# The end of a transformer layer: order of work and buffers of the last five row tiles

**Profile.** How to read it: one execution, slowest core, us unless ns; L and a number is a source line. 1 busy time by engine, 2 the same in 40 slices (tenths; PEclk the granted TensorE clock), 3 DMA queues, 4 the chain that set the end, 5 groups by cost and what they waited for, 6 DMA issues and landing times.

```text
span 362.3 us, 5485 instructions; the slowest of 8 cores (359.1 to 362.3 us)
## 1 busy us (share of the span) xinstructions
PE 336.6 (93%) x1770; PEld 166.1 (46%) x1802; DVE 198.7 (55%) x366; ACT 110.8 (31%) x213; POOL 85.0 (23%) x49
## 2 busy tenths in 40 slices
PE   6699999999998999899999999999999999999462
PEld 6564455544443444344455444444444544444120
DVE  1526877620633433202365587877878786866721
ACT  1314434431000000431364333454344344443300
POOL 8100000000000000000220253445535343555522
PEclk9989999999999999999999999999999999999666
DMA  5999999905100000240441555567865656663341
GB/s 137 194 216 235 252 230 256 224 8 176 57 3 0 0 2 0 48 131 0 99 52 58 109 119 156 129 140 186 166 179 123 167 124 131 162 174 88 89 146 58
DMA packets 46636, 43.68 MB, mean 121 GB/s; under 512 B 36112, under 2 KB 36112, under 8 KB 46608
## 3 DMA queue, kind: packets, MB, share of 16 engines
q1 hardware_dynamic: 42304, 34.94, 37.6%
q0 software_dynamic: 4304, 8.39, 13.6%
HBM read 31.52 MB, written 8.39 MB: 110 GB/s over the span
## 4 chain that ended last, share of the span: by engine, by line
PE 83%; DVE 4%; DMA 4%; issue 3%; ACT 3%; POOLq 1%; SPq 0%; DVEq 0%; ACTq 0%
PE psF L291 25%; PE psF L361 16%; PE psF L377 14%; PE psBF L388 12%; PE psBF L344 7%; PE psF L309 6%; DMA xbuf<-x 3%; PE psBF L275 2%; ACT xn L608 1%; DVE st L517 1%; ACT xqf L580 1%; PE psF L317 1%; DMA xqT<-xq 1%; DVE st L496 1%; POOLq L183 1%
## 5 line engine op out<-in xcount | busy, mean ns | idle before, releaser
L260 POOL TENSOR_TENSOR x1b<-x,bb_sb 128x1024 f32<-128x1024 f32 x16 | 37.6, 2349 | 171.9 <-DVE x L491 171.9
L388 PE MATMUL psBF<-wqt_sb,xqT 128*128 128x512 bf16 x254 | 62.7, 402 | 8.5 <-DVE t L510 4.9
L361 PE MATMUL psF<-xnT,QT 128*128 128x512 bf16 (+3 forms) x316 | 61.2, 347 | 0.2
L377 PE MATMUL psF<-Vt,AT_sb 128*128 128x512 bf16 x263 | 60.2, 379 | 0.4
L291 PE MATMUL psF<-wv_sb,xnT 128*128 128x512 bf16 x202 | 46.4, 379 | 0.3
L388 PEld LDWEIGHTS psBF<-wqt_sb,xqT 128*128 128x128 bf16 x256 | 26.2, 103 | 42.7 <-issue 15.9
L590 ACT ACTIVATE A_sb<-psF,st 128x1024 bf16<-128x1024 f32 (+7 forms) x24 | 20.5, 859 | 82.0 <-DVE st L460 80.2
L361 PEld LDWEIGHTS psF<-xnT,QT 128*128 128x128 bf16 x320 | 30.2, 98 | 30.5
L266 POOL TENSOR_TENSOR outf<-t,x1b 128x1024 f32<-128x1024 f32 x16 | 37.6, 2350 | 27.7 <-DVE t L510 27.7
L377 PEld LDWEIGHTS psF<-Vt,AT_sb 128*128 128x128 bf16 x272 | 26.1, 98 | 29.4
L456 DVE TENSOR_REDUCE st<-psF 128x1 f32<-128x1024 f32 (+7 forms) x24 | 21.5, 911 | 23.5 <-PE psF L361 13.0
(11 more groups left out here) (47 smaller groups left out, 274.2 us busy)
## 6 DMA issues: line engine op xcount, KB each, us to landing
xbuf<-x SPq DMA_DIRECT2D x16, 512.0 KB, 12.8
xr<-x SPq DMA_DIRECT2D x16, 512.0 KB, 4.5
y<-outf SPq DMA_DIRECT2D x16, 512.0 KB, 3.3
wv_sb<-wv POOLq DMA_DIRECT2D x4, 512.0 KB, 17.3
wqT_sb<-wqT POOLq DMA_DIRECT2D x4, 512.0 KB, 46.4
wkT_sb<-wkT POOLq DMA_DIRECT2D x4, 512.0 KB, 51.8
wqt_sb<-wqt POOLq DMA_DIRECT2D x1, 2048.0 KB, 9.6
wsb_sb<-wsb SPq DMA_DIRECT2D x1, 512.0 KB, 19.8
```

The costliest lines, as they stand in the source:

```text
L260: g.tensor_add(x1b[h % 4][:], x1[h % 2][:], bb[:]).then_inc(sem["s_x1b"], 1)
L361: ins = te.matmul(psS[k][:, b:b + n], QT[:, kc * S + ti * 128: kc * S + (ti + 1) * 128], xnT[:, c0:c0 + n], start=(kc == 0), stop=(kc == K ...
L377: ins = te.matmul(psMM[:, sl * 512:(sl + 1) * 512], AT_sb[h % 2][:, jj, :], Vt[:, jj * D + sl * 512: jj * D + (sl + 1) * 512], start=(jj = ...
L388: ins = te.matmul(psFF[:, sl * 512:(sl + 1) * 512], xqT[j % 2][:, kc, :], wqt[:, kc * D + sl * 512: kc * D + (sl + 1) * 512], start=(kc == ...
```

**Starting point.**

| what | value |
|---|---|
| median of 3 runs | 365.45 us (365.39 to 365.61) |
| profiled execution | 364.22 us, span of its slowest core 362.3 us (all cores 359.1 to 362.3) |
| TensorE, matmuls busy | 336.6 us, 93% of the span |
| VectorE busy | 198.7 us, 55% |
| one half of line 491 (residual) or 510 (scale out), VectorE | 747 ns |
| line 517 (row maximum of 1024), VectorE | 1220 ns |
| line 580 (scale 1024), ScalarE | 1148 ns |
| line 266 (add 1024), GpSimd | 2350 ns |
| chain that ended last, from 285 us: line 388 / 377 / 361 | 21.6% / 15.2% / 13.2% |

**Reference program.**

```
x = x + softmax(causal(Q K^T / 32)) V      with Q, K, V from layernorm(x)
h = layernorm(x)
s = max(|h|, per row) / 127                x_q = round(h / s)
x = x + (x_q @ weight_q^T) * s * weight_scale + bias
```

**Patch.** Behind the last scores the loop is unrolled by hand. TensorE does the first half of the feed-forward of tile 11, then the value products of tiles 14 and 15 one behind the other, then the second half of 11, then 12 and 13. Tiles 14 and 15 are transposed by TensorE (eight transposes each) and copied out by ScalarE, in place of the DMA. VectorE's steps are written in a new order. The intermediate rows of tile 15 go to buffers that are dead by then (A_sb, AT_sb, xr), and the scaled output alternates between two buffers. The last tile's final addition moves from GpSimd to VectorE, in two halves with a store each. Lines of the diff, cut:

```
+LATE = NT - LAG - 1
+NTP = NT - 2
...
             # TensorE, behind the loop over the 16 scores
+            feed_forward(LATE, 0)
+            attend(NT - 2)
+            attend(NT - 1)
+            feed_forward(LATE, 1)
+            for j in range(LATE + 1, NTP):
+                feed_forward(j, 0)
+                feed_forward(j, 1)
+            te.wait_ge(sem["s_exp"], nhalf(NT - 1))
+            transpose_q(NT - 2)
+            transpose_q(NT - 1)
+            for j in range(NTP, NT):
+                feed_forward(j, 0)
+                feed_forward(j, 1)
...
+            def transpose_q(j):
+                te.wait_ge(sem["s_rnd"], j + 1)
+                for c in range(KC):
+                    ins = te.transpose(psTQ[j - NTP][:, c * 128:(c + 1) * 128],
+                                       xq[j % 2][:, c * 128:(c + 1) * 128], ident[:])
+                ins.then_inc(sem["s_trq"], 1)
...
             # VectorE, behind the loop
+            scale_out(LATE, 0)
+            residual(NT - 2)
+            quant_scale(NT - 3)
+            residual_stats(NT - 2)
+            residual(NT - 1)
+            round_rows(NT - 3)
+            residual_stats(NT - 1)
+            scale_out(LATE, 1)
+            quant_scale(NT - 2)
+            scale_out(LATE + 1, 0)
+            quant_scale(NT - 1)
+            scale_out(LATE + 1, 1)
+            round_rows(NT - 2)
+            scale_out(LATE + 2, 0)
+            round_rows(NT - 1)
+            scale_out(LATE + 2, 1)
+            scale_out(NT - 2, 0)
+            scale_out(NT - 2, 1)
+            for sl in range(2):
+                scale_out(NT - 1, sl)
+                add_last(sl)
...
             # ScalarE, behind the loop
+            scale_rows(NT - 3)
+            normalize2(NT - 2)
+            normalize2(NT - 1)
+            scale_rows(NT - 2)
+            scale_rows(NT - 1)
+            copy_xqt(NT - 2)
+            copy_xqt(NT - 1)
...
             # GpSimd, behind the loop
+            add_bias(NT - 2)
+            add_bias(NT - 1)
+            for j in range(LATE, NT - 1):
+                add_out(j)
```

More of the change, by code:

```diff
@@ L49 @@
     "s_bn2", "s_stat2", "s_negm2", "s_ln2", "s_rstd2", "s_nmr2", "s_xn1",
-    "s_amax", "s_xsc", "s_inv", "s_xqf", "s_rnd",
-    "s_ffn", "s_t2", "s_out",
+    "s_amax", "s_xsc", "s_inv", "s_xqf", "s_rnd", "s_trq", "s_xqT",
+    "s_ffn", "s_t2", "s_out", "s_outl",
 )
@@ L137, in build_nc, with xn1_of, xqf_of, x1b_of @@
     psFF = psBF[:].bitcast(F32)
+    psTQ = [psF1[:].bitcast(BF16)[:, 0:1024], psF2[:].bitcast(BF16)[:, 0:1024]]
+    def xn1_of(h):
+        return xn1[:] if h < NT - 1 else A_sb[0][:].bitcast(F32)
+    def xqf_of(h):
+        return xqf[:] if h < NT - 1 else A_sb[1][:].bitcast(F32)
+    def x1b_of(h):
+        return x1b[h % 4] if h < NT - 1 else xr[(NT - 2) % 2]
+    def t2_of(j):
+        if j > LATE and (j - LATE) % 2 == 1:
+            return AT_sb[1][:].rearrange("p c r -> p (c r)").bitcast(F32)
+        return t2[:]
+    def xqT_of(j):
+        return AT_sb[0][:, 0:KC, :] if j == NTP - 1 else xqT[j % 2][:]
     groups = [("v", t, sl) for t in range(NT) for sl in range(2)]
@@ L214, in sync_program @@
                         sem[f"d_xr{r % 2}"], 16)
-                if 0 <= m < NT:
+                if 0 <= m < NTP:
                     sy.wait_ge(sem["s_rnd"], m + 1)
-                    if m >= 2:
+                    if m == NTP - 1:
+                        sy.wait_ge(sem["s_av"], 2 * (NT - 1))
+                    elif m >= 2:
                         sy.wait_ge(sem["s_ffn"], 2 * (m - 1))
-                    sy.dma_start_transpose(xqT[m % 2][:], xq[m % 2][:]).then_inc(
+                    sy.dma_start_transpose(xqT_of(m), xq[m % 2][:]).then_inc(
                         sem[f"d_xqT{m % 2}"], 16)
-                if j >= 0:
+                if 0 <= j < NT - 1:
                     tj = ORDER[j]
@@ L233, in sync_program @@
                         sem[f"d_AT{i % 2}"], 16)
+            tj = ORDER[NT - 1]
+            for sl in range(2):
+                cols = slice(sl * 512, (sl + 1) * 512)
+                sy.wait_ge(sem["s_outl"], sl + 1)
+                sy.dma_start(y_h[tj * 128:(tj + 1) * 128, cols],
+                             outf[(NT - 1) % 2][:, cols]).then_inc(
+                    sem[f"d_y{(NT - 1) % 2}"], 16)
             sy.wait_ge(sem["d_y0"], 16 * (NT // 2))
-            sy.wait_ge(sem["d_y1"], 16 * (NT // 2))
+            sy.wait_ge(sem["d_y1"], 16 * (NT // 2 + 1))
         def gpsimd_program(g):
@@ L253, in gpsimd_program, with add_bias, add_out @@
             g.wait_ge(sem["d_bb"], 16)
[L254 to L266, removed]
+            def add_bias(h):
+                g.wait_ge(sem["s_x1"], 2 * (h + 1))
+                if 4 <= h < NT - 1:
+                    g.wait_ge(sem["s_out"], h - 3)
+                g.tensor_add(x1b_of(h)[:], x1[h % 2][:], bb[:]).then_inc(sem["s_x1b"], 1)
+            def add_out(j):
+                g.wait_ge(sem["s_t2"], 2 * (j + 1))
+                g.wait_ge(sem["s_x1b"], j + 1)
+                if j >= 2:
+                    g.wait_ge(sem[f"d_y{j % 2}"], 16 * (j // 2))
+                g.tensor_add(outf[j % 2][:], t2_of(j), x1b_of(j)[:]).then_inc(sem["s_out"], 1)
+            for i in range(LAGA, NT):
+                add_bias(i - LAGA)
+                if 0 <= i - LAG < LATE:
+                    add_out(i - LAG)
+            add_bias(NT - 2)
+            add_bias(NT - 1)
+            for j in range(LATE, NT - 1):
+                add_out(j)
         def tensor_program(te):
@@ L381, in attend, with feed_forward @@
                     ins.then_inc(sem["s_av"], 1)
[L383 to L392, removed]
+            def feed_forward(j, sl):
+                if j < NTP:
+                    te.wait_ge(sem[f"d_xqT{j % 2}"], 16 * (j // 2 + 1))
+                else:
+                    te.wait_ge(sem["s_xqT"], j - NTP + 1)
+                wait(te, "s_t2", 2 * (j - 1) + sl + 1)
+                for kc in range(KC):
+                    ins = te.matmul(psFF[:, sl * 512:(sl + 1) * 512],
+                                    xqT_of(j)[:, kc, :],
+                                    wqt[:, kc * D + sl * 512: kc * D + (sl + 1) * 512],
+                                    start=(kc == 0), stop=(kc == KC - 1))
+                ins.then_inc(sem["s_ffn"], 1)
+            def transpose_q(j):
[4 more added lines that the diff above has]
+                ins.then_inc(sem["s_trq"], 1)
             te.wait_ge(sem["d_mask"], 16)
             te.wait_ge(sem["d_wqt"], 16)
[L396 to L400, removed]
+            for i in range(NT):
+                h, j = i - LAGA, i - LAG
+                scores(i)
+                if h >= 0:
                     attend(h)
-                for f in range(it * FPT, min((it + 1) * FPT, NF)):
+                for f in range(i * FPT, min((i + 1) * FPT, NF)):
                     late_queries(f)
@@ L405, in tensor_program @@
                     te.wait_ge(sem["s_evF"], NF)
-                if j >= 0:
-                    feed_forward(j)
+                if 0 <= j < LATE:
+                    feed_forward(j, 0)
[11 more added lines that the diff above has]
+            for j in range(NTP, NT):
+                feed_forward(j, 0)
+                feed_forward(j, 1)
         def vector_program(v):
@@ L478, in round_rows @@
                     v.wait_ge(sem[f"d_xqT{m % 2}"], 16 * (m // 2))
-                v.tensor_scalar(xq[m % 2][:], xqf[:], C_RND, C_RND,
+                v.tensor_scalar(xq[m % 2][:], xqf_of(m), C_RND, C_RND,
                                 ALU.add, ALU.subtract).then_inc(sem["s_rnd"], 1)
@@ L493, in residual, with residual_stats @@
                                            ALU.add).then_inc(sem["s_x1"], 1)
+            def residual_stats(h):
+                hst = st3[h % 6]
                 for sl in range(2):
@@ L502, in residual, with scale_out @@
                                 ALU.mult).then_inc(sem["s_negm2"], 1)
-            def scale_out(j):
+            def scale_out(j, sl):
+                cols = slice(sl * 512, (sl + 1) * 512)
                 v.wait_ge(sem["d_wsb"], 16)
[L506 to L512, removed]
+                if j > LATE:
+                    v.wait_ge(sem["s_av"], 2 * NT)
+                    v.wait_ge(sem["s_out"], j - 1)
+                else:
+                    wait(v, "s_out", j)
+                v.wait_ge(sem["s_ffn"], 2 * j + sl + 1)
+                v.scalar_tensor_tensor(t2_of(j)[:, cols], psFF[:, cols], st3[j % 6][:, 27:28],
+                                       wsb[:, cols], ALU.mult,
+                                       ALU.mult).then_inc(sem["s_t2"], 1)
             def quant_scale(h):
@@ L516, in quant_scale @@
                 v.wait_ge(sem["s_xn1"], h + 1)
-                v.reduce_max(hst[:, 26:27], xn1[:], axis=AX.X,
+                v.reduce_max(hst[:, 26:27], xn1_of(h), axis=AX.X,
                              apply_absolute_value=True).then_inc(sem["s_amax"], 1)
```

(59 more changed lines are left out.)

**Forecast.** Behind the last scores, one tile's serial path through VectorE and ScalarE bounds the kernel before, then VectorE; feed-forwards ending near 349 instead of 356 plus 1.5 us saved give 353 to 354. Predicted 357.0 us, range 354.5 to 360.8.

**Outcome.** Run time went down by 2.4%.

| | median | range | runs |
|---|---|---|---|
| before | 365.42 us | 364.35 to 365.61 | 4 |
| changed | 356.06 us | 355.55 to 357.5 | 4 |

The ratio is 0.9756 (95% interval 0.9721 to 0.9791): 9.4 us less, where 8.4 us less were forecast. In the profiled executions the cores' spans go from 359.1 to 362.3 us down to 352.1 to 354.8 us.

What follows compares the result with a forecast made beforehand.

Steps and rivals of the forecast that it cites:

- The main cause, overlapping the passes of the last two tiles: Behind the last scores: tile 15's value product comes about 5 us earlier, near 327, so passes of tiles 14 and 15 overlap.
- VectorE's sum: Tile 14's residual to tile 13's last step: 13.5 us, about 17 with waits; tile 15's rows ready near 340, not 346.
- Transposes in place of a DMA: Before the last feed-forwards: transposes on TensorE and a copy replace a DMA of 3.09 us.
- The clock: TensorE near 331: pauses up to 2.3 us expected; if the clock falls anyway, 3 us of gain go back, to 360.
- The end: Last tile's final addition: two VectorE halves, the first hidden, replace GpSimd's 2.36 us and save about 1.5 us more.

**Why the prediction was right, and where its steps were not.**

**The main cause, overlapping the passes of the last two tiles.** The forecast said that behind the last scores one tile's serial path through VectorE and ScalarE sets the time, and that an early value product of tile 15 would let the passes of tiles 14 and 15 overlap, with VectorE as the limit. That holds. In the changed kernel the rows of tile 15 are rounded 26.8 us behind the last scores, against 31.5 before. With only the order on VectorE and ScalarE changed so that one tile follows the other again, they are rounded after 31.5 us as before and the kernel takes 362.5 us: 6.2 us of the 8.9 that the ratio of 0.9756 is worth (1 less 0.9756, times 365) are gone, about 1 of them by a slower clock ahead of the transposes. With the value products put back to their old place on TensorE, and two of VectorE's steps moved to suit, the kernel takes 359.9 us, 4.6 us of the gain lost, and the rows are rounded after 29.0. (Losses go by the ratio of each kernel to its own runs of the kernel before, and are uncertain by 1.5 to 2 us.) Neither half gives the whole: an early product has nowhere to go while VectorE has not read tile 14's out of the same accumulator (TensorE waited 4.09 us for that), and an overlapped order on VectorE has nothing to work on before the product is there. The parts add up to more than the whole, since what the two halves give together is lost with either, and since both undone kernels have a slow feed-forward of tile 13 behind a longer pause (5.3 and 6.5 us on their slowest cores, where 3.6 is the full clock).

**VectorE's sum.** Forecast were some 17 us of VectorE's work from the residual of tile 14 to the last step of tile 13. Measured: from 325.4 us, where that residual ends, to 343.2 us, 17.8 us. Of these 1.5 were not in the forecast: the last rounding took 2.18 us instead of 0.69, beside GpSimd's addition. The rows came 4.7 us earlier and not 6, and yet the last feed-forward ended when it was forecast to, 34.5 us behind the last scores against 34.6 (349 less 314.4). Between the rounded rows and the two feed-forwards the forecast left 1.8 us for transposes and copy (349 less 7.2 less 340), and there were 0.6 to 0.8: tile 14 goes first, and tile 15's copy runs beside it. That these two misses cancel is luck. Little of those 1.5 us lies on the path: the copy of tile 14's rows, which its feed-forward needs as well, ended only 0.3 us before that feed-forward began (on core 0, where all records are there: 339.05 plus 1.01, against 340.37). That is read from the trace and was not run.

**Transposes in place of a DMA.** Forecast: a DMA of 3.09 us leaves the path. The size was right, 2.4 us when the DMA was put back (357.6 us), and the mechanism was wrong: that the size came out is luck. With the DMA the feed-forward of tile 14 waits for its transfer, but starts at the same time as with the transposes, 27.5 us behind the last scores, and tile 15's rows arrive while it runs. But TensorE then has one pause of 2.0 to 2.2 us just ahead of the last two feed-forwards, and on six of eight cores these took 8.75 us instead of 7.07. On the two others they took 7.07, and the last matmul ended when it does in the changed kernel. The transposes split that pause, and in the changed kernel those two feed-forwards took 7.07 us on every core whose records are all there. Whether it is the shorter pause or the transposes themselves that kept the clock was not run.

**The clock.** Two steps failed. First, the forecast expected pauses of up to 2.3 us and took the clock to hold through them, because it had fallen in longer ones. In the changed kernel pauses of 2.1 to 2.4 us are there, and on four of the eight cores the clock fell. Second, the forecast would then have 3 us go back. Nothing did, as the timeline of core 3 shows, where it fell (start, length, engine, line, operation):

```profile
332.03 2.94 PE L432 MATMUL psBF<-wqt_sb,xqT 128*128 128x512 bf16 x8 [2.32 <-DVE t L581]
334.93 4.43 PE L432 MATMUL psBF<-wqt_sb,AT_sb 128*128 128x512 bf16 x16
...
341.28 7.07 PE L432 MATMUL psBF<-wqt_sb,xqT 128*128 128x512 bf16 x32
```

The eight matmuls of 332.03 take 2.94 us instead of the 1.89 of a core that kept its clock, but VectorE, not TensorE, is the limit there, and the last two feed-forwards start 27.4 us behind the last scores (341.28 less 313.88), as on cores 0, 1 and 5, which kept their clock. A slow clock costs what it adds on the chain, and here that was nothing. The clock is also the lesser part of the whole: with small matmuls in the pauses of the kernel before, so that both last feed-forwards ran at full clock, it gained 1.6 us of the 8.9.

**The end.** Two VectorE halves in the place of GpSimd's one addition were given 1.5 us. Put back, GpSimd's addition costs 2.3 us by the runs and 1.9 us by the trace. The mechanism holds, and the term was a little small at most.

**What to carry to other kernels.**

At the end of a software pipeline, where the stages that kept the main engine full have run out, look for the serial path of one tile and give the last tiles' passes a common order on every engine they cross; with one side put back, 6.2 or 4.6 of the 8.9 us were lost here. Read a slow clock by where it stands: before a wait for another engine it cost nothing, right ahead of the last matmuls 1.7 us. And when a transfer is replaced by work on the main engine, ask what that work does to its pauses as well as what the transfer took.

**What the runs showed of the hardware that was not expected.**

**VectorE's rounding waits for GpSimd's addition.** In the changed kernel, the view of line 544 alone (count, shortest, median and longest in ns, first and last start in us, shapes):

```profile
L544 DVE TENSOR_SCALAR xq<-xqf x15: 682/694/696, 186.6 to 339.1; 128x1024 bf16<-128x1024 f32 x15
L544 DVE TENSOR_SCALAR xq<-A_sb x1: 2182/2182/2182, 340.4 to 340.4; 128x1024 bf16<-128x1024 f32 x1
```

The sixteenth began 0.9 us after a GpSimd addition of 1024 columns and ended 0.55 us after that addition's end (339.45 plus 2.54 is 341.99; 340.36 plus 2.18 is 342.54), on all eight cores with 2.18 to 2.19 us. With the value products put back to their old place the same pair gave 1.41 us and again an end 0.55 us behind GpSimd's; with the two tiles' passes put one behind the other no addition ran beside it and it took 0.69. GpSimd's own addition took 2.54 instead of 2.35 us when a rounding was under way at its start. The first half of the last addition on VectorE shows the same: 1.20 us beside GpSimd's addition of tile 14, 0.69 for the second half alone. The scale-outs and the statistics, which ran beside GpSimd too, kept their 0.75 and 1.28 us.

The Trainium skill's page "SBUF — State Buffer", section "Who interferes with whom", has the two engines share one pair of ports, which VectorE takes in a mode that works with two ports, as a `tensor_scalar` can: "Whoever issues first gets the shared pair for the whole instruction; the other **fully blocks** (not throttle)." If the rounding, which is a `tensor_scalar`, runs in such a mode, which no view here shows, it should by that rule move on only when the addition has ended, and the trace agrees, with its end 0.55 us behind the addition's in both kernels.

**Pauses of the same length, two outcomes for the clock.** The pause ahead of the second half of tile 12's feed-forward was 2.09, 2.32, 2.21 and 2.21 us on the cores whose granted clock then fell to 0.50, 1.2 GHz, and 2.18, 2.26, 2.32 and 2.39 us on those that stayed at 1.00, 2.4 GHz. With the transposes by DMA, pauses of 2.0 to 2.2 us before the last two feed-forwards gave six falls in eight. So the length of one pause did not decide it here; what did stays open.
